# Asking for the next chunk's x later: steps 48, 56, 64 and 76 in place of 20, 30, 44 and 74

### Which function is being tuned?

```python
x_dbl = einsum('bld,kd->blk', x, x_proj_w)            # delta_un | B | C
delta = softplus(einsum('blr,dr->bld', delta_un, dt_proj_w) + dt_proj_b)
A = -exp(A_log)
dae = exp(einsum('bld,dn->bldn', delta, A))
dbx = einsum('bld,bln,bld->bldn', delta, B, x)
state = dae_t * state + dbx_t                         # a scan over l
y_t = einsum('bdn,bn->bd', state, C_t)
x = layernorm(x + y + x * D_param)
out = einsum('bln,nk->blk', x, weight) * scale
out = out * tanh(|out|) / (|out| + EPS)               # then |out| is capped at 0.99
x = layernorm(x + out)
```

### What was edited?

One tuple of step numbers. In chunks 0, 1 and 2, the four requests that GpSimd issues for the next chunk's x move to later steps; the data, the slots, the semaphores and the order among the quarters stay.

```diff
-S_XQ = (20, 30, 44, 74)
+S_XQ = (48, 56, 64, 76)
```

### What does the profiler show before the change?

The page is one execution under the profiler, slowest core; times in us unless marked ns, Lnnn a source line. Parts: engine busy times, 40 slices in busy tenths (PEclk is TensorE's granted clock), DMA queues, the critical chain, the costliest instruction groups (busy, mean ns, idle before and its releaser), DMA issues.

```text
span 1271.2 us, 28226 instructions; the slowest of 8 cores (1259.5 to 1271.2 us)
## 1 busy us (share of the span) xinstructions
PE 924.7 (73%) x8754; PEld 584.4 (46%) x8913; DVE 1167.4 (92%) x615; ACT 988.4 (78%) x1711; POOL 959.5 (75%) x656
## 2 busy tenths in 40 slices
PE   4466666675698996765587997676689998878851
PEld 1344444444455654444454554444455555445431
DVE  1999999999999999999998899999999999999725
ACT  1577776777777899899777699999877798988444
POOL 1976767677996767889996577798997667799932
PEclk9588898989899998888899899888789999999976
DMA  7497778665569865443659875345649975567955
GB/s 111 92 150 130 135 115 148 110 115 102 121 114 192 177 140 75 59 119 80 158 102 154 167 161 91 64 82 125 136 91 169 166 146 107 100 142 154 167 101 158
DMA packets 336433, 159.67 MB, mean 126 GB/s; under 512 B 311216, under 2 KB 319632, under 8 KB 334496
## 3 DMA queue, kind: packets, MB, share of 16 engines
q1 hardware_dynamic: 325680, 133.32, 54.5%
q0 software_dynamic: 10608, 24.55, 11.7%
HBM read 83.29 MB, written 25.23 MB: 85 GB/s over the span
## 4 chain that ended last, share of the span: by engine, by line
DVE 27%; ACT 25%; issue 22%; POOL 7%; PE 6%; SPq 6%; DMA 5%; ACTq 1%; DVEq 0%; POOLq 0%
DVE h L1530 25%; ACT dae_x L1162 12%; ACT dae_x L1160 7%; POOL g L617 3%; SPq L485 3%; SPq L440 2%; POOL r_b L721 2%; DMA x_b<-xT 2%; PE pa L860 1%; PE pb L929 1%; DMA w_sl<-wbf 1%; DMA out<-r_b 1%; ACT delta L1143 1%; ACT delta L1149 1%; PE pa L1022 1%
## 5 line engine op out<-in xcount | busy, mean ns | idle before, releaser
L1530 DVE TENSOR_TENSOR_SCAN h<-dae_x,pa 128x1024 bf16<-128x1024 f32 x512 | 1120.4, 2263 | 28.4 <-PE pa L860 17.3
L617 POOL TENSOR_TENSOR g<-h,C_rep 128x1024 bf16<-128x1024 bf16 x320 | 678.0, 2126 | 215.0 <-DVE h L1530 207.9
L860 PE MATMUL pa<-diagB,uT 128*128 128x128 bf16 x4096 | 365.1, 232 | 239.4 <-DVE h L1530 228.0
L1160 ACT ACTIVATE dae_x<-delta,c_A 128x512 f32<-128x512 bf16 x512 | 367.1, 717 | 186.2 <-DVE h L1530 184.9
L860 PEld LDWEIGHTS pa<-diagB,uT 128*128 128x128 bf16 x4096 | 271.8, 103 | 416.4 <-issue 397.4
L1162 ACT ACTIVATE dae_x<-delta,c_A 128x511 f32<-128x511 bf16 x512 | 361.7, 707 | 0.0
L929 PE MATMUL pb<-r_b,w_sl 128*128 128x512 bf16 x746 | 194.0, 381 | 12.1 <-DMA w_sl<-wbf 10.9
L822 PE MATMUL pb<-g,eye_b 128*128 128x512 bf16 x318 | 131.2, 413 | 12.6 <-DVE h L1530 3.5
L839 PE MATMUL pb<-diagC,hT 128*128 128x128 bf16 x1536 | 129.4, 232 | 2.8 <-DMA hT<-h 2.6
L839 PEld LDWEIGHTS pb<-diagC,hT 128*128 128x128 bf16 x1536 | 107.8, 105 | 22.6 <-issue 10.2
L929 PEld LDWEIGHTS pb<-r_b,w_sl 128*128 128x128 bf16 x768 | 71.8, 98 | 85.8 <-issue 15.6
(11 more groups left out here) (175 smaller groups left out, 734.5 us busy)
## 6 DMA issues: line engine op xcount, KB each, us to landing
w_sl<-wbf SPq DMA_DIRECT2D x64, 512.0 KB, 4.3
x_b<-xT POOLq DMA_DIRECT2D x16, 512.0 KB, 8.6
wbf<-wsw POOLq DMA_DIRECT2D x16, 512.0 KB, 6.2
out<-r_b SPq DMA_DIRECT2D x8, 1024.0 KB, 4.3
C_rep<-bcscr SPq DMA_DIRECT2D x20, 256.0 KB, 4.4
out<-r_b POOLq DMA_DIRECT2D x4, 1024.0 KB, 6.4
hT<-h SPq DMA_TRANSPOSE x192, 3.6
out<-diagB SPq DMA_DIRECT2D x4, 512.0 KB, 5.9
```

What stands on the lines that cost most here:

```text
L617: e.tensor_tensor(s.g[:, g % NG, :, :], s.h[:, p, :, :], s.C_rep[:, GP.index(p), :, :], ALU.mult).then_inc(S["cmul"], 1)
L860: mm = e.matmul(s.ps_b[:, k % 2, n, tb * 128:(tb + 1) * 128], s.uT[:, j % 3, tb, :], s.diagB[:, p, tb, n, :], start=True, stop=True, skip_ ...
L1160: e.activation(s.dae_x[:, k % 3, 0, :], s.delta[:, j % 3, :], AF.Exp, scale=s.c_A[:, n:n + 1])
L1530: e.tensor_tensor_scan(s.h[:, p, :, :].rearrange("p n t -> p (n t)"), s.dae_x[:, k % 3, :, :].rearrange("p n t -> p (n t)"), s.ps_b[:, k % ...
```

### How long did it take before?

| | before |
|---|---|
| time, median of 3 | 1273.83 us (1272.97 to 1273.92) |
| the profiled execution: its time, and the span of its slowest core (core 4) | 1272.74 us, 1271.2 us |
| spans of cores 0 to 7 | 1264.3, 1259.5, 1266.6, 1261.5, 1271.2, 1268.4, 1264.8, 1267.1 us |
| busy: VectorE, ScalarE, GpSimd, TensorE | 92%, 78%, 75%, 73% |
| one scan, mean, and the idle time ahead of all 512 | 2263 ns, 28.4 us, of it 17.3 us until TensorE's matmul (line 860) |
| x from issue to landing, 512 KB | median 8.6 us, longest 20.5 us |
| w_sl (weights) from issue to landing, 512 KB | median 4.3 us |

### What was predicted before the run?

VectorE's scans were taken to bound the kernel, leaving only waits between them to gain. The slowest core would gain 7.8 us, less 1 us for new waits: 1273.83 - 7 = 1267 us, range 1262 to 1273 us.

### What happened to the run time?

The edit saved 0.85% of the run time.

| | before | after |
|---|---|---|
| time, median | 1273.88 us (1272.97 to 1273.92 in three of 4 runs) | 1262.48 us (1261.4 to 1263.33, 4 runs) |
| ratio to before, 95% interval | | 0.9915, 0.9901 to 0.993 |
| the profiled execution: its time, and the span of its slowest core | 1272.74 us, 1271.2 us (core 4) | 1263.33 us, 1261.8 us (core 1) |

The kernel is 11.4 us faster, against 7 us forecast; the time lies inside the stated range, half a microsecond above its lower end.

What follows compares the result with a forecast made beforehand.

Steps and rivals of the forecast that it cites:

- Only waits between scans can be gained or lost: VectorE: scans of 2263 ns make 1159 of the 1271.2 us span; the change gains or loses only waits between them.
- The request of step 30 on top of the transposes of r is the cause: Chunks 1 and 2: this x transfer delays SyncE's queue, weights and scans; core 4 waited 11.5 us in all.
- Chunk 3, which asks for no x, shows what the others would be without it: Chunk 3, with the same weights and transposes, ran 88 scans in 192.11 us without a wait.
- Late requests still land in time for step 90, and cost at most small new waits: Last request, step 76: some 31 us before its readers, longest landing 20.5 us; 1 us kept for waits at steps 48-76.
- The sum: Slowest core: core 4 would end at 1259.7 us, core 7 at about 1263.4 us; 7.8 us gain, 1 us kept back.
- The range, 1262 to 1273 us: Range given around the forecast 1267 us, with chances of 0.76 faster, 0.16 within 0.2% and 0.08 slower.
- The way to the other side: Three requests within 16 steps delay a weight tile; stalls in chunks 1 and 2 add about 4 us, 1278 us; slower: 0.08.
- The 1 us that I kept for new waits: Steps 48 to 76: an allowance of 1 us for small new waits, taken off the 7.8 us gain.
- The 4 us that it was priced at: Chunks 1 and 2: a stall like core 4's in each would add about 4 us to the time before, 1278 us.

### Why was the prediction right, and what was mis-sized?

The main cause of the gain: before the change, the x transfers of steps 20 and 30 fell on the stretch of chunks 1 and 2 in which SyncE's queue transposes r, h and e and loads the dense layer's weights. Beside them the transposes landed late (those of h in 11.1 us in place of 3.8 us in the median), the queue fell behind, the weights went out late (15.3 us after the load ahead of them in place of 7.4 us, on core 4), TensorE waited for them (6.15 us there), and the scans for TensorE (7.04 us). Moved past the transposes of r, the same requests hold up nothing in those chunks: idle time ahead of the scans of steps 0 to 89, in the mean of the eight cores, fell from 2.03 to 0.00 us in chunk 1 and from 5.71 to 0.81 us in chunk 2, 6.9 us in all. The last scan ends 6.6 us earlier in the mean (1193.4 to 1186.8 us). A part of the scans' waits is TensorE's clock: on core 4 it fell to 0.50 while TensorE waited for the weights, and a further wait of 1.58 us followed at that clock.

- *Only waits between scans can be gained or lost.* Right: a scan takes 2263 ns in both kernels.
- *The request of step 30 on top of the transposes of r is the cause.* Right in kind, and one step short. With three quarters of the bytes of those transposes left out, old and new steps came within 0.8 us (1264.76 and 1264.0 us). With only a quarter of x's bytes at the old steps, the time was 1261.74 us and the waits were gone, so GpSimd's issuing has no part in it that shows. But the request of step 30 does not do it alone. Put back alone, it made 3.76 us of idle time in chunk 2 and 1266.43 us; moved alone, with the one of step 20 left in place, it took the waits away (0.98 us, 1263.47 us). Together they do more than the sum: SyncE's queue issued the 11th of the 16 transposes of r in chunk 2 6.0 us after the scan of its step began with both, 3.9 us with the second alone, 2.2 us with the first alone and 1.9 us with neither. Nor are the transposes all of it: with three quarters of the weights' bytes left out, the waits of chunk 2 fell to 1.64 us as well.
- *Chunk 3, which asks for no x, shows what the others would be without it.* Right: the 0.81 us left in chunk 2 are about the 0.87 us that chunk 3 had before.
- *Late requests still land in time for step 90, and cost at most small new waits.* Right: no wait for them appears, and x lands in 7.3 us in the median (slowest core after) against 8.6 us (slowest core before). The 1 us that I kept for new waits was not used in chunks 1 and 2; in chunk 0 there are other waits than before, 3.84 us at most on one core, of the same mean (1.14 against 1.23 us).
- *The sum: core 7 takes over as the slowest with 1267.1 - 3.73 = 1263.4 us, so 7.8 us less 1 us.* This is the mis-sized term: 7 us were forecast, and 9 to 11 us measured. I took one wait off core 7, its largest, and the sum names none of the other six cores, among them core 5, which at 1268.4 us was longer than core 7. Core 7's waits of chunks 1 and 2 were 6.2 us (0.70 and 5.51 us), and 0.79 us of them are left; its span became 1259.4 us. With each core's waits of chunks 1 and 2 taken off its span, and 0.8 us left on each, the longest would have been 1261.7 us (cores 5 and 7), 9.5 us under the 1271.2 us of core 4; the longest measured is 1261.8 us. But that is core 1, which has a wait of 3.84 us in chunk 0 (before, core 2 had 3.98 us there), so part of this agreement is luck. The slowest of eight gains more than the mean, because the waits were of another size on every core: in the profiled executions the mean span fell by 5.4 us (1265.4 to 1259.9, worked out from the listed spans) and the longest by 9.4 us, as the distance from the mean to the longest shrank from 5.8 to 1.9 us. That one execution of before overstates it: in the mean of two later sets of runs of before (13 and 7) the distance is 4.2 and 3.4 us, of the 4 runs of after 2.1 us. So most of the gain is the cores' mean, and 1 to 2 us are the distance.
- *The range, 1262 to 1273 us.* The measured 1262.48 us lies just inside. No row was given for its ends, so that it held is in part luck.
- *The way to the other side, new stalls among the weight loads at steps 48 to 64.* It did not come: chunks 1 and 2 have no wait there. x beside the loads of the weights and the transposes of h and e, without those of r, does no harm here. The 4 us that it was priced at were not worked out from any row.

Of the mechanism one part is shown and one is open. Shown: in the same 18 us of chunk 2 on core 4, the packets of SyncE's queue took 93% of the time of the 16 DMA engines in both kernels, but moved 1.96 MB beside the x transfer and 3.14 MB without it, and a transpose of h took 11.1 us from issue to landing instead of 3.8 us. The Trainium skill, in "DMA: Bandwidth & Descriptors", section "Issuing engines are not separate DMA queues", says that transfers begun by different engines run on the same 16 DMA engines and interleave; the trace agrees, as SyncE's transposes land late (the 11.1 us) while GpSimd's transfer is in flight. Open: why chunk 1, with the same requests and loads, waits less than chunk 2 (2.03 against 5.71 us), and where on the way of a packet the time is lost.

### What carries over to other kernels?

A prefetch with time to spare should be put where the DMA queue that feeds the critical engine has slack, not as early as its buffer is free; how far that queue's issues lag behind their place in the program shows the slack. Two transfers can cost more together than apart: here one alone cost next to nothing, the other about half of the wait. On several cores, a stall whose size differs from core to core costs the slowest of them, so removing it gains more than its mean, and the gain has to be summed over all waits of every core rather than read from the largest one.

### What did the runs show of the hardware?

A DMA engine's busy share does not tell what it moves: at the same 93% for one queue's packets, the bytes moved in 18 us were 1.96 MB beside another queue's 512 KB transfer and 3.14 MB without it. The hold-up shows at the issuer: SyncE's queue needed 6.19 us for the issue of a transpose that otherwise takes 1.2 us. The size of the neighbour's transfer made the difference: with 128 KB requests of x at the same steps the queue issued the 11th transpose of r 1.9 us after its step's scan began, with 512 KB ones 6.0 us. A wait of TensorE can cost more than itself: after 6.15 us without the weights the granted clock was 0.50, and five matmuls took 2.34 us in place of 1.24 us.
